# A Mamba, attention and MLP block on one core: inner normalisation factor from the outer variance, probe instructions removed

## The chip, the core and the metric

The kernel runs on one core of one Trainium2 chip. The metric is device time in microseconds, the median of three runs. The engines are TensorE (PE; PEld is its weight load), VectorE (DVE), ScalarE (ACT), GpSimd (POOL) and SyncE (SP, which issues all DMAs here).

## What is computed

32 images of 224 x 224 x 3 are cut into 196 patches of 768 values and projected to C = 192 channels. With a class token and 77 text tokens that makes T = 274 tokens an image. Then, for each image:

```
h = h + mamba_ln(layernorm(h))       # two directions of a selective scan, 384 channels x 16 states
h = h + ffn(layernorm(h))
ffn(x): n = _ln(x) * g + b;  x = x + attention(n)     # 12 heads of 16
        n = _ln(x) * g + b;  return x + mlp(n)        # 192 -> 768 -> 192, gelu
_layernorm(x) = (x - mean) / sqrt(var + 1e-5);  _ln the same with rsqrt, before g and b
```

In the second half of the batch (the "small" images) attention and MLP are gated sums of three variants with fewer channels. The attention's `_ln` works on the result of the outer `_layernorm`: it normalises what has been normalised before.

## The kernel before, in words

Channels lie on the partitions (two halves of 96, CH) and the 274 tokens along the free axis, all in float32. A mean over channels is therefore a TensorE product with a matrix of 1/192 (`mean_w`), and a centring is a product with the identity less that matrix (`centre_w`, built in `front`). The program is written out by hand for each engine; semaphores carry the order.

**The steps.** `program` calls `front`, then `step(b, f, e, a)` once for each image, two of them in the body of a hardware loop, then `finish`. In one step image b goes through its scans, `a` (the next one) is prepared (patch product, outer normalisation, in-projection, convolution, dt), `f` (the one before) has its mixer output normalised and its attention, and `e` (two before) the end of its MLP. A step has 2 x 18 gaps. Each gap holds one of VectorE's three long instructions of a scan unit: L973 (B times dt u), L990 (the scan), L994 (times C). Whatever else an engine has to do is put behind or before these by gap number. TensorE adds up the states into `y_ps` (`ysum_part`, L433), three parts for each unit, ScalarE makes the decays (`exps`, L749) and SP loads B and C rows spread over the partitions (`spread_rows`). VectorE's L973 of a unit waits until TensorE has added up the unit two before.

**The normalisations of f.** Four of them run through the same places: TensorE centres (`f_centre_mm`, L512) at the gaps of `CENTRE_GAPS`, ScalarE squares (L756) into `sq_f`, TensorE takes the mean (`f_var_mm`, L421) at the gaps of `VAR_GAPS`, ScalarE computes `rstd_f` = exp(-0.5 ln(var + eps)) (`rstd`, L760 and L762), and VectorE multiplies the centred values in `f_ps` by it (`scale_by`, L1020):

```
CENTRE_GAPS = (5, 7, 9, 32)      # L287
VAR_GAPS = (6, 8, 10, 33)        # L288
```

Number 0 is the mixer's own (result in `cen`, then `add_mixer` makes `h2`), number 1 the outer one of `h2` (result in `res`, kept for the residual sum), number 2 the inner one of `res` (result in `cen`, then `affine`, L1027, with g and b) and number 3 the one in front of the MLP. The attention follows from gap 11: `qk_mms` (L527) at 11, 17 and 22, `v_mms` at 12, scores from 13 on. Between them stands the preparation of the next image: in gap 8 VectorE centres `xn` (L1015) and ScalarE has the Silu (L777, L778), then squares `xn` (L756 into `xp`); in gap 9 TensorE has `x_proj_mm` and the mean of those squares, ScalarE copies the result to `dt_lo` and `bc_s` (stored to memory and loaded again by `spread_rows`) and makes `rstd_a`; from gap 10 on come the three dt products (`dt_mm`, L495) and VectorE's `dt_max` (L1059).

**The opening and the tail.** `front` waits for the fourteen weight transfers (`s_w`), makes the constants and prepares image 0. Before that wait VectorE, GpSimd, TensorE and ScalarE run a scratch experiment: `scratch` on VectorE (L1218) and on TensorE (L693), nine products on GpSimd (L414), two activations on ScalarE (L932, L933). It writes to buffers that are filled anew later, and VectorE's wait for weights stands behind its end. `finish` runs the whole of f's 36 gaps and five more for the last image, with no scan beside it.

Of the kernel before, what the change touches and what calls it, by code (L numbers as in the profile page):

```python
# [113 lines left out]
def build(nc, patches, txt, tok_w, feat, w_in, inner, x_proj, dt_w, w_out, w_qk, w_v, w_proj,  # L114
          fc1, fc1_b, fc2, gumbel, rows, out):
    with ExitStack() as ctx:
# [77 lines left out]
        p_dve = sem("probe_vector")  # L194
        p_pool = sem("probe_pool")
        p_pe = sem("probe_tensor")
        p_act = sem("probe_scalar")
# [220 lines left out]
        def _(pe):  # L418
# [274 lines left out]
            def scratch():  # L693
                pe.wait_ge(s_cp, 10)
                pe.wait_ge(p_dve, 17)
                for _ in range(2):
                    for r in range(4):
                        rows = slice(32 * r, 32 * r + 32)
                        mm = pe.matmul(f_ps[0:QT, r, 0:T], ident[rows, 0:QT], hid[rows, 0, :], start=True, stop=True)
                for _ in range(3):  # L700
                    for r in range(2):
                        rows = slice(32 * r, 32 * r + 32)
                        mm = pe.matmul(f_ps[0:QT, r, 0:T], ident[rows, 0:QT], hid[rows, 0, :], start=True, stop=True)
                for _ in range(3):
                    for r in range(2):
                        rows = slice(64 * r, 64 * r + 64)
                        mm = pe.matmul(f_ps[0:QT, r, 0:T], ident[rows, 0:QT], hid[rows, 0, :], start=True, stop=True)
                mm.then_inc(p_pe, 1)
# [254 lines left out]
        def _(dve):  # L963
# [254 lines left out]
            def scratch():  # L1218
                u = f_ps[:, 0:3, :].rearrange("p b t -> p (b t)")
                u_in = u[:, 0:4 * T]  # L1220
                u_row = u[:, 4 * T:5 * T]
                a = hid[:, 0:4, :].rearrange("p n t -> p (n t)")
                o = hs[1][:, 0:4, :].rearrange("p n t -> p (n t)")
                dec = decay[1][:, 0:4, :].rearrange("p n t -> p (n t)")
                dve.memset(hid[:, :, :], 0.5).then_inc(p_dve, 1)
                dve.memset(decay[1][:, :, :], 0.5).then_inc(p_dve, 1)
                dve.wait_ge(p_dve, 2)
                dve.tensor_tensor(u_in, a, dec, ALU.mult).then_inc(p_dve, 1)
                dve.wait_ge(p_dve, 3)
                dve.tensor_tensor_scan(o, dec, u_in, 0.0, ALU.mult, ALU.add).then_inc(p_dve, 1)  # L1230
                dve.wait_ge(p_dve, 4)
                dve.tensor_scalar(u_row, hid[:, 0, :], 0.5, None, ALU.mult).then_inc(p_dve, 1)
                dve.wait_ge(p_dve, 5)
                dve.tensor_tensor(u_in.rearrange("p (n t) -> p n t", n=4), hid[:, 0:4, :],
                                  u_row.unsqueeze(1).broadcast_to([128, 4, T]), ALU.mult).then_inc(p_dve, 1)
# [152 lines left out]
```

## Time and profile before

| | us |
|---|---|
| median of 3 runs | 6067.06 |
| the three runs | 6065.94, 6067.06, 6072.43 |
| span of the profiled execution | 6065.1 |
| VectorE busy | 5575.6 (92%) |
| TensorE busy | 5150.6 (85%) |
| ScalarE busy | 3813.9 (63%) |

The profiled execution's own time is its span, 6065.1 us, and the 1 to 2 us around it by which the nearest runs are longer. Before the first L973 of image 0, at 85.87 us, lies the opening; the last scan instruction ends at 5864.6 us, and the tail from there takes 200 us. How to read it: one row stands for one group of instructions or one instruction; "idle before" is time in which that engine stood still just before it, with the instruction that ended the wait. A float32 product appears as two records, so the two products of a mean are "x4".

### The profile page before, as it was taken

The page shows a single profiled execution, that of the slowest core. Times are in us where ns is not written, and L with a number is a line of the kernel's source. Part 1 is how long each engine was busy: PE and PEld are TensorE (multiplying, and loading weights), DVE is VectorE, ACT ScalarE, POOL GpSimd, SP SyncE. Part 2 cuts the span into 40 slices and gives each one's busy share as a digit, 9 for nine tenths or more (in the row PEclk, how much of TensorE's full clock was granted, in tenths as well). Part 3 has the DMA queues.
Part 4 walks back from the last instruction along what each step waited for, and adds up shares of the span by engine and source line. Part 5 has one row for each costly group of instructions (what it writes and reads, how often), then busy time and mean ns, then how long its engine had stood idle before and what let it go on. Part 6 is the DMA issues. An engine that isn't in the chain of part 4 may idle for free.

```text
span 6065.1 us, 74390 instructions
## 1 busy us (share of the span) xinstructions
PE 5150.6 (85%) x22856; PEld 3475.0 (57%) x22856; DVE 5575.6 (92%) x6086; ACT 3813.9 (63%) x9604; POOL 25.4 (0%) x23
## 2 busy tenths in 40 slices
PE   4788888888888888888888889888888888888888
PEld 3555555555555555555555556565556655565554
DVE  7999999999999999999999999999999999999962
ACT  3466666566666566666566676666676667666654
POOL 1000000000000000000000000000000000000000
PEclk8899889888989898888899999898999999999986
DMA  2112112112112112112112112112112112112100
GB/s 84 62 57 64 52 47 67 59 44 66 53 44 66 59 44 66 53 44 66 59 44 66 53 44 66 59 44 65 53 46 67 51 52 65 40 59 66 40 24 2
DMA packets 56938, 327.99 MB, mean 54 GB/s; under 512 B 13245, under 2 KB 15741, under 8 KB 23626
## 3 DMA queue, kind: packets, MB, share of 16 engines
q1 hardware_dynamic: 56490, 322.53, 16.8%
q8 instruction: 218, 3.57, 0.2%
q14 instruction: 230, 1.88, 0.1%
HBM read 313.52 MB, written 8.98 MB: 53 GB/s over the span
## 4 chain that ended last, share of the span: by engine, by line
DVE 41%; PE 28%; issue 23%; ACT 6%; DVEq 1%; ACTq 0%; DMA 0%; POOL 0%; POOLq 0%
DVE hs L990 14%; PE y_ps L433 6%; DVE hs L973 5%; DVE hs L994 4%; DVE neg_max L1099 4%; PE f_ps L546 4%; PE f_ps L597 3%; DVE xc L1053 3%; PE f_ps L608 3%; PE f_ps L512 3%; PE f_ps L503 2%; PE f_ps L558 2%; DVE hid L1109 2%; ACT hid L822 2%; PE a_ps L471 1%
## 5 line engine op out<-in xcount | busy, mean ns | idle before, releaser
L990 DVE TENSOR_TENSOR_SCAN hs<-decay,hs 128x2192 f32<-128x2192 f32 x384 | 1811.1, 4716 | 9.0 <-DVE decay L980 2.2
L433 PE MATMUL y_ps<-hs,ident 128*128 128x274 f32 x5376 | 1643.9, 440 | 80.2 <-DVE hs L998 29.8
L749 ACT ACTIVATE decay<-dt,inner_s 128x273 f32<-128x273 f32 x3072 | 1382.3, 515 | 71.3 <-issue 35.5
L433 PEld LDWEIGHTS y_ps<-hs,ident 128*128 128x128 f32 x5376 | 1091.8, 212 | 407.7 <-issue 113.7
L973 DVE TENSOR_TENSOR hs<-b_rows,dtu 128x2192 f32<-128x2192 f32 x384 | 935.3, 2436 | 63.1 <-PE y_ps L433 38.6
L546 PE MATMUL f_ps<-qk 64*92 64x274 f32 x2304 | 712.0, 448 | 294.2 <-ACT hid L822 275.7
L994 DVE TENSOR_TENSOR hs<-hs,c_rows 128x2192 f32<-128x2192 f32 x384 | 934.7, 2434 | 3.4
L822 ACT ACTIVATE hid<-f_ps,neg_max 92x274 f32<-92x274 f32 x1152 | 543.0, 478 | 357.1 <-DVE neg_max L1099 357.0
L546 PEld LDWEIGHTS f_ps<-qk 64*92 64x92 f32 x2304 | 339.7, 172 | 609.9 <-ACT hid L822 414.4
L839 ACT ACTIVATE hid<-f_ps 92x273 f32<-92x273 f32 (+1 forms) x1152 | 418.1, 394 | 430.3 <-PE f_ps L558 427.3
L558 PE MATMUL f_ps<-ident,hid 92*92 92x92 f32 x3456 | 479.5, 272 | 106.5 <-DVE hid L1109 68.7
L558 PEld LDWEIGHTS f_ps<-ident,hid 92*92 92x92 f32 x3456 | 357.1, 139 | 343.6 <-issue 143.0
L1099 DVE TENSOR_REDUCE neg_max<-f_ps 92x1 f32<-92x274 f32 x1152 | 437.7, 428 | 51.8 <-PE f_ps L546 50.1
L471 PE MATMUL a_ps<-xn,w_in_s 96*128 96x274 f32 x1536 | 452.7, 420 | 8.8 <-ACT xi L772 5.2
L512 PE MATMUL f_ps<-res,centre_w 96*96 96x274 f32 x768 | 242.6, 467 | 197.8 <-DVE res L1077 110.1
L756 ACT ACTIVATE hid<-f_ps 96x548 f32<-96x548 f32 x128 | 79.1, 618 | 461.0 <-PE f_ps L512 461.0
L471 PEld LDWEIGHTS a_ps<-xn,w_in_s 96*128 96x128 f32 x1536 | 296.7, 203 | 88.5 <-issue 15.2
L608 PE MATMUL f_ps<-hid,fc_s 128*96 128x274 f32 x1152 | 300.1, 415 | 52.2 <-ACT hid L860 50.4
L1053 DVE SCALAR_TENSOR_TENSOR xc<-xi,inner_s,xc 128x274 f32<-128x274 f32 x576 | 289.6, 504 | 20.1
L512 PEld LDWEIGHTS f_ps<-res,centre_w 96*96 96x96 f32 x768 | 135.5, 187 | 291.7 <-DVE res L1077 123.9
L608 PEld LDWEIGHTS f_ps<-hid,fc_s 128*96 128x96 f32 x1152 | 195.4, 172 | 146.2 <-ACT hid L860 62.4
L853 ACT ACTIVATE hid<-f_ps,fc_b_s 128x274 f32<-128x274 f32 x384 | 183.4, 489 | 149.0 <-PE f_ps L597 149.0
(133 smaller groups left out, 5903.9 us busy)
## 6 DMA issues: line engine op xcount, KB each, us to landing
b_rows<-bc_rows SPq DMA_DIRECT2D x128, 1096.0 KB, 5.6
c_rows<-bc_rows SPq DMA_DIRECT2D x128, 1096.0 KB, 5.6
xp<-in_patches SPq DMA_DIRECT2D x32, 588.0 KB, 7.6
out<-h SPq DMA_DIRECT2D x32, 205.5 KB, 2.1
bc_rows<-bc_s SPq DMA_DIRECT2D x64, 34.2 KB, 1.5
h<-in_txt SPq DMA_DIRECT2D x32, 57.8 KB, 2.3
w_in_s<-in_w_in SPq DMA_DIRECT2D x1, 1152.0 KB
fc_s<-in_fc SPq DMA_DIRECT2D x2, 576.0 KB
```

The lines of the kernel that those rows point to most:

```text
L433: mm = pe.matmul(y_ps[:, 0:T], ident[:, :], hs[q % 2][:, n, :], start=(q % 2 == 0 and n == 0), stop=(q % 2 == 1 and n == end - 1))
L471: mm = pe.matmul(a_ps[:, j % 2, 0:T], w_in_s[:, i, d, j * 128:(j + 1) * 128], xn[parity(b)][:, i, :], start=(i == 0), stop=(i == 1))
L512: mm = pe.matmul(f_ps[0:CH, o, 0:T], centre_w[:, int(i != o), :], x[:, i, :], start=(i == 0), stop=(i == 1))
L546: pe.matmul(f_ps[0:QT, t, 0:T], qk[rows, hd % 2, QS[t]:QS[t] + QT], qk[rows, 2, :], start=True, stop=True).then_inc(sc_mm, 1)
L558: mm = pe.transpose(f_ps[0:QT, 3 + n % 2, k * QT:(k + 1) * QT], prob[hd % 2][:, t, QS[k]:QS[k] + QT], ident[0:QT, 0:QT])
L608: mm = pe.matmul(f_ps[0:CH, VARIANTS[v][2][i], 0:T], fc2_s[:, ch, i * CH:(i + 1) * CH], hid[:, HC * v + ch, :], start=(ch == 0), stop=(ch ...
L749: e = act.activation(decay[half][:, n, t], dt[d][:, u, t], ACT.Exp, scale=inner_s[:, d, u, s:s + 1])
L822: act.activation(prob[hd % 2][:, t, :], f_ps[0:QT, t, 0:T], ACT.Exp, scale=-1.0, bias=neg_max[:, hd % 2, t:t + 1], accum_out=row_sum[:, hd ...
L973: dve.tensor_tensor(x[:, :, :], states[half][:, :, :], dtu[d][:, u, :].unsqueeze(1).broadcast_to([128, NH, T]), ALU.mult).then_inc(dbu_don ...
L990: dve.tensor_tensor_scan(i, a, i, 0.0, ALU.mult, ALU.add).then_inc(scan_done, 1)
L994: dve.tensor_tensor(x[:, :, :], x[:, :, :], reads[half][:, :, :], ALU.mult)\
L1099: dve.tensor_reduce(neg_max[:, hd % 2, t:t + 1], f_ps[0:QT, t, 0:T], AX_X, ALU.min)\
```

## The change

The inner normalisation (number 2) gets no centring, squares and mean of its own. The outer one's result has mean 0 and variance v / (v + eps), with v the outer variance that already stands in `f_ps` bank 2. Its factor times the outer factor is 1 / sqrt(v (1 + eps) + eps^2). ScalarE computes both factors in gap 8 (`rstd_twice`), the second into `rstd_n`, a row of `hid`, and VectorE multiplies the same centred values twice: by `rstd_f` into `res`, by `rstd_n` into `cen`, and applies the affine. Gaps 9 and 10 keep nothing of it. The semaphore counts follow. The scratch experiment with its four semaphores is taken out on all engines. The attention from gap 11 on stays where it was.

```diff
+        eps2_c = sb("eps2_c", [128, 1])
+        rstd_n = hid[0:CH, 16, :]
...
-        CENTRE_GAPS = (5, 7, 9, 32)
-        VAR_GAPS = (6, 8, 10, 33)
+        CENTRE_GAPS = (5, 7, 32)
+        VAR_GAPS = (6, 8, 33)
...
-            pool.wait_ge(s_cp, 10)
-            pool.wait_ge(p_dve, 7)
-            for n in range(9):
-                wait(pool, p_pool, n)
-                pool.tensor_tensor(hs[1][:, 4:8, :], hid[:, 0:4, :], hid[:, 4:8, :], ALU.mult).then_inc(p_pool, 1)
...
-                    f_centre_mm(*[(res, r_ready, at(f, 1, 1)), (h2, h2_ready, at(f, 1, 1)), (res, f_y, at(f, 4, 2)),
-                                      (res, x3_step, uneven(f, small, 2, 5, 5 if small else 2))][j])
+                    f_centre_mm(*[(res, r_ready, at(f, 1, 1)), (h2, h2_ready, at(f, 1, 1)),
+                                  (res, x3_step, uneven(f, small, 2, 5, 5 if small else 2))][j])
...
-                scratch()
...
+            def rstd_twice(f):
+
+                act.wait_ge(f_var, at(f, 3, 2))
+                act.activation(rstd_f[:, :], f_ps[0:CH, 2, 0:T], ACT.Ln, bias=eps_c[0:CH, 0:1]).then_inc(f_ln, 1)
+                act.activation(rstd_n, f_ps[0:CH, 2, 0:T], ACT.Ln, bias=eps2_c[0:CH, 0:1], scale=1.0 + EPS)\
+                    .then_inc(f_ln, 1)
+                act.wait_ge(f_ln, at(f, 4, 2))
+                act.activation(rstd_f[:, :], rstd_f[:, :], ACT.Exp, scale=-0.5).then_inc(f_rstd, 1)
+                act.wait_ge(f_ln, at(f, 4, 3))
+                act.activation(rstd_n, rstd_n, ACT.Exp, scale=-0.5).then_inc(f_rstd, 1)
...
-                    rstd(f_ps[0:CH, 2, 0:T], rstd_f, f_var, at(f, 4, j + 1), f_ln, at(f, 4, j + 1), f_rstd)
+                    if j == 1:
+                        rstd_twice(f)
+                    else:
+                        rstd(f_ps[0:CH, 2, 0:T], rstd_f, f_var, at(f, 3, j + 1), f_ln, at(f, 4, 2 * j if j else 1), f_rstd)
...
-                act.wait_ge(p_pe, 1)
-                act.activation(hid[0:QT, 9:11, :], f_ps[0:QT, 0:2, 0:T], ACT.Exp, scale=-1.0).then_inc(p_act, 1)
-                act.activation(hid[0:QT, 11:13, :], f_ps[0:QT, 0:2, 0:T], ACT.Exp, scale=-1.0).then_inc(p_act, 1)
...
-                    scale_by((cen, res, cen, cen)[j], f_ps[0:CH, 0:2, 0:T], rstd_f, f_rstd, at(f, 4, j + 1), f_y)
+                    if j == 1:
+                        scale_by(res, f_ps[0:CH, 0:2, 0:T], rstd_f, f_rstd, at(f, 4, 2), f_y)
+                        scale_by(cen, f_ps[0:CH, 0:2, 0:T], rstd_n, f_rstd, at(f, 4, 3), f_y)
+                    else:
+                        scale_by(cen, f_ps[0:CH, 0:2, 0:T], rstd_f, f_rstd, at(f, 4, 2 * j if j else 1), f_y)
                     if j == 0:
                         add_mixer(f)
-                    if j >= 2:
-                        affine(f, j - 2, small)
+                    else:
+                        affine(f, j - 1, small)
...
                 dve.memset(eps_c[:, :], EPS).then_inc(s_c, 1)
+                dve.memset(eps2_c[:, :], EPS * EPS).then_inc(s_c, 1)
...
-                scratch()
                 dve.wait_ge(s_w, 16 * len(LOADS))
```

## Rows read from the trace of the kernel before

**Rows 1.** The page: span, busy us by engine; a DMA issue (last: us to landing).

```profile
span 6065.1 us, 74390 instructions
PE 5150.6 (85%) x22856; PEld 3475.0 (57%) x22856; DVE 5575.6 (92%) x6086; ACT 3813.9 (63%) x9604; POOL 25.4 (0%) x23
...
bc_rows<-bc_s SPq DMA_DIRECT2D x64, 34.2 KB, 1.5
```

**Rows 2.** The waits of VectorE over the whole span, longest first.

```profile
DVE cen L1020 <- ACT rstd_f L762: 98.0, 52, 7.9
DVE hs L973 <- PE y_ps L433: 38.6, 64, 1.2
```

**Rows 3.** Timeline of the opening: start, us, engine, line, what, [idle before].

```profile
48.15 0.61 ACT L933 ACTIVATE hid<-f_ps 92x548 f32<-92x548 f32 x1
48.96 0.23 DVE L1276 TENSOR_TENSOR h<-feat_s 96x1 f32<-96x1 f32 x2 [9.39 <-ACT hid L933]
51.10 5.81 PE L445 MATMUL a_ps<-xp,tok_w_s 128*96 128x196 f32 x24 [3.53 <-DVE bias_sum L1291]
```

**Rows 4.** Opening by stretches: length, busy PE, PEld, DVE, ACT, POOL; PEclk, DMA share, GB/s.

```profile
25.50:26.00 0.50, 0.00 (x0) 0.00 (x0) 0.50 (x1) 0.00 (x0) 0.42 (x1) 1.00 0.04 9
26.00:27.00 1.00, 0.00 (x0) 0.00 (x0) 0.96 (x2) 0.00 (x0) 1.00 (x1) 1.00 0.00 0
```

**Rows 5.** Timeline, step at 1127.6 us, gaps 8 to 12; L973 of first and last such step.

```profile
287.40 2.44 DVE L973 TENSOR_TENSOR hs<-b_rows,dtu 128x2192 f32<-128x2192 f32 x1 [0.35 <-PE y_ps L433]
...
1168.68 0.43 ACT L762 ACTIVATE rstd_f<-rstd_f 96x274 f32<-96x274 f32 x1
...
1170.99 0.72 DVE L1020 TENSOR_TENSOR res<-f_ps,rstd_f 96x548 f32<-96x548 f32 x1
...
1171.62 0.71 DVE L1015 TENSOR_TENSOR xn<-h,a_ps 96x548 f32<-96x548 f32 x1
...
1171.76 2.09 PE L512 MATMUL f_ps<-res,centre_w 96*96 96x274 f32 x8 [0.74 <-DVE res L1020]
...
1173.41 0.66 ACT L756 ACTIVATE xp<-xn 96x548 f32<-96x548 f32 x1
...
1175.31 1.17 PE L421 MATMUL a_ps<-xp,mean_w 96*96 96x274 f32 x4
...
1181.06 0.75 DVE L1027 TENSOR_SCALAR cen<-cen,feat_s 96x274 f32<-96x274 f32 x2
...
1181.86 2.12 PE L527 MATMUL f_ps<-cen,w_qk_s 96*128 96x274 f32 x8 [0.82 <-DVE cen L1027]
...
1184.29 1.09 PE L433 MATMUL y_ps<-hs,ident 128*128 128x274 f32 x4
...
1185.51 2.44 DVE L973 TENSOR_TENSOR hs<-b_rows,dtu 128x2192 f32<-128x2192 f32 x1 [0.36 <-PE y_ps L433]
...
5569.80 2.44 DVE L973 TENSOR_TENSOR hs<-b_rows,dtu 128x2192 f32<-128x2192 f32 x1 [0.35 <-PE y_ps L433]
```

**Rows 6.** Two stretches of 15 and 10 us, as in rows 4: gaps 9 to 11; the tail.

```profile
1171.00:1186.00 15.00, 13.28 (x56) 9.21 (x56) 14.47 (x14) 12.47 (x26) 0.00 (x0) 1.00 0.01 3
5910.00:5920.00 10.00, 6.18 (x13) 3.14 (x13) 1.94 (x4) 1.54 (x3) 0.00 (x0) 0.50 0.00 0
```

**Rows 7.** Timeline of the tail, the last image's inner normalisation.

```profile
5909.74 0.72 DVE L1020 TENSOR_TENSOR res<-f_ps,rstd_f 96x548 f32<-96x548 f32 x1 [7.90 <-ACT rstd_f L762]
...
5910.52 3.97 PE L512 MATMUL f_ps<-res,centre_w 96*96 96x274 f32 x8 [1.80 <-DVE res L1020]
...
5918.36 0.72 DVE L1020 TENSOR_TENSOR cen<-f_ps,rstd_f 96x548 f32<-96x548 f32 x1 [7.90 <-ACT rstd_f L762]
```

**Rows 8.** ScalarE's groups by line and form: busy us, mean ns | idle before.

```profile
L760 ACT ACTIVATE rstd_f<-f_ps,eps_c 96x274 f32<-96x274 f32 x128 | 62.2, 486 | 254.7 <-PE f_ps L421 254.2
```

**Rows 9.** Stretches, as in rows 4: two steps that follow each other.

```profile
5141.81:5324.73 182.92, 162.61 (x742) 109.91 (x742) 174.41 (x193) 124.62 (x312) 0.00 (x0) 0.93 0.18 56
5324.73:5510.49 185.76, 160.93 (x729) 108.81 (x727) 174.43 (x192) 121.14 (x304) 0.00 (x0) 0.91 0.17 54
```

More of the change, by code:

```diff
@@ L193, in build @@
         s_x = sem("patches_loaded")
[L194 to L197, printed above, removed]
         s_txt = [sem(f"txt_loaded{i}") for i in range(2)]
@@ L276, in build @@
                  (fc1_s, fc1), (fc1_b_s, fc1_b), (fc2_s, fc2), (gate, gumbel)]
-        CONSTS = 20
+        CONSTS = 21
         PAIRED = (0, 5, 11)
@@ L516, in f_var_mm @@
             def f_var_mm(f, j):
-                pe.wait_ge(f_sq, at(f, 4, j + 1))
+                pe.wait_ge(f_sq, at(f, 3, j + 1))
                 mean_mm(f_ps[:, 2, :], sq_f, f_var)
@@ L691, in step @@
                         fronts(b, d, a, gap)
[L693 to L708, printed above, removed]
             def front():
-                scratch()
                 pe.wait_ge(s_w, 16 * len(LOADS))
@@ L878, in fine_late @@
                     j = CENTRE_GAPS.index(gap)
-                    squares(f_ps[0:CH, 0:2, 0:T], sq_f, f_cen, at(f, 4, j + 1), f_sq)
+                    squares(f_ps[0:CH, 0:2, 0:T], sq_f, f_cen, at(f, 3, j + 1), f_sq)
                 if gap in QK_GAPS[1:]:
@@ L1216, in step @@
                         fronts(b, d, a, gap)
[L1218 to L1235, printed above, removed]
-                dve.wait_ge(p_dve, 6)
-                dve.tensor_tensor_scan(o, dec, u_in, 0.0, ALU.mult, ALU.add).then_inc(p_dve, 1)
-                dve.wait_ge(p_pool, 1)
-                dve.wait_ge(p_dve, 7)
-                dve.tensor_tensor_scan(o, dec, u_in, 0.0, ALU.mult, ALU.add).then_inc(p_dve, 1)
-                dve.wait_ge(p_dve, 8)
-                dve.tensor_tensor(u_in.rearrange("p (n t) -> p n t", n=4), hid[:, 0:4, :],
-                                  u_row.unsqueeze(1).broadcast_to([128, 4, T]), ALU.mult).then_inc(p_dve, 1)
-                dve.wait_ge(p_dve, 9)
-                dve.tensor_tensor_scan(o, dec, u_in, 0.0, ALU.mult, ALU.add).then_inc(p_dve, 1)
-                dve.wait_ge(p_dve, 10)
-                dve.scalar_tensor_tensor(out=decay[1][:, 4, :], in0=u_row, scalar=0.5, in1=hid[:, 9, :],
-                                         op0=ALU.mult, op1=ALU.add).then_inc(p_dve, 1)
-                dve.tensor_reduce(neg_max[:, 0, 0:2], f_ps[0:QT, 0:2, 0:T], AX_X, ALU.min).then_inc(p_dve, 1)
-                dve.wait_ge(p_dve, 12)
-                dve.tensor_scalar(u_row, hid[:, 0, :], 0.5, None, ALU.mult).then_inc(p_dve, 1)
-                dve.wait_ge(p_dve, 13)
-                dve.tensor_tensor(u_row, hid[:, 0, :], hid[:, 1, :], ALU.mult).then_inc(p_dve, 1)
-                dve.wait_ge(p_dve, 14)
-                dve.tensor_tensor(decay[1][:, 5, :], hid[:, 0, :], hid[:, 1, :], ALU.mult).then_inc(p_dve, 1)
-                dve.wait_ge(p_dve, 15)
-                dve.tensor_tensor(u_in, a, dec, ALU.mult).then_inc(p_dve, 1)
-                dve.wait_ge(p_dve, 16)
-                dve.tensor_tensor_scan(o, dec, u_in, 0.0, ALU.mult, ALU.add).then_inc(p_dve, 1)
-                dve.wait_ge(p_pool, 9)
-                dve.wait_ge(p_dve, 17)
-                dve.wait_ge(p_act, 2)
@@ L1281, in front @@
                 dve.memset(gate[2 * C // 6:CH, 2:3], 0.0).then_inc(s_c, 1)
-                dve.wait_ge(s_c, 12)
+                dve.wait_ge(s_c, 13)
                 dve.tensor_reduce(gate_sum[:, 0:1], gate[:, 0:3], AX_X, ALU.add).then_inc(s_c, 1)
                 dve.tensor_copy(gate_sum[:, 1:2], gate[:, 0:1]).then_inc(s_c, 1)
-                dve.wait_ge(s_c, 14)
+                dve.wait_ge(s_c, 15)
                 dve.wait_ge(s_cp, 10)
```

## The prediction

> **What bounds the kernel now.** I read the page first, for the shares: VectorE is busy in 5575.6 of 6065.1 us, 92% [rows 1]. So the other engines count only where VectorE waits for them. Next I read who makes VectorE wait [rows 2]: 98.0 us for ScalarE's `rstd_f` (the normalisation factor), 38.6 before L973 for the sums in `y_ps`. Against a gain of 1% (60 us) these are small sums, so each has to be placed. Then came the timeline of the opening [rows 3] and the DMA share beside it [rows 4]; one step of the loop [rows 5, 6]; and the tail, where the last image's attention runs with no scan to hide it [rows 7]. A step is one image, 36 gaps, some 183 us [rows 9]. The inner normalisation stands in gaps 9 and 10, once a step, and once more in the tail.
>
> **The opening, the scratch experiment out.** VectorE's first useful instruction, L1276 at 48.96 us, waits for ScalarE's second probe activation (from 48.15 on) [rows 3]. Its other wait is for the weights. In the stretch 25.50 to 26.00 us the DMA engines are busy in 0.04 of the time and the packets trickle out at 9 GB/s [rows 4]. So without the probes L1276 starts near 26.0 us: 48.96 - 26.0 = 23.0 us gained. Bounds: the transfers end no earlier than 25.5 (gain 23.5), and their completion may be seen late, up to 1.5 us (the smallest transfer of the loop takes that from issue to landing [rows 1]; gain 21.5). One thing works against it. TensorE has just run its probe products when it starts the patch products (L445, 5.81 us for 24 records) [rows 3]; without them it may start at the low clock. The same kind of work, a centring, took 2.09 us at a granted clock of 1.00 and 3.97 at 0.50 [rows 5, 7], so 1.9 x 5.81 - 5.81, some 5 us, at worst. I take 23, between 16.5 and 23.5. SP issues the loads as before, GpSimd's nine products had nobody behind them, and the one new memset lies under the loads.
>
> **The loop, TensorE's share.** Each image loses one centring (four products) and one mean (two products). In gap 9 the centring takes 2.09 us, and a mean (that of the next image's squares, of the same form) 1.17 [rows 5]. ScalarE loses one Square, 0.66 us on the same form; its four Ln (486 ns [rows 8]) and four Exp (0.43 us) stay four each. VectorE loses no instruction: the four L1020 products remain, and the affine too; the second of them and the affine (0.72 + 0.75 us) move from gap 10 to gap 8. With VectorE 92% busy, the loop can gain only where VectorE waits for this.
>
> In the step at 1127.6 us that place is visible. `cen` is scaled in gap 10 without a wait. The qk products start at 1181.86 after TensorE waited 0.82 us for the affine, then come a dt product and the last `y_ps` part at 1184.29, and VectorE's L973 waits for that: 0.36 us [rows 5]. That wait is 0.35 to 0.36 us in 30 of the 31 steps that have it (first and last of the 30 in [rows 5]), somewhat longer in the 31st. Now the qk products find `cen` ready since gap 8. TensorE is spared the 0.82 us and the mean's 1.17, 2.0 us in sum. The centring's 2.09 us are not gained in full, since what follows waits for ScalarE (below). 2.0 us cover 0.36 with 1.6 to spare. So the loop gains 31 x 0.355 = 11 us, hardly more: the next thing late is VectorE itself. From both sides: nothing (0), if something else ends that wait; 11 is the whole of it.
>
> **What the change adds in gap 8.** ScalarE computes two logarithms and two exponentials there. `rstd_f` is ready 0.5 us later (one Ln of 486 ns in front of its Exp). VectorE reads it at 1170.99, the Exp ended at 1168.68 + 0.43 = 1169.11 [rows 5]: 1.9 us of slack, 1.4 left. The second factor comes 0.4 us after the first, still before VectorE is there. Behind the pair ScalarE's queue holds the Silu, then the Square of the next image's `xn`: 0.9 us later, from 1173.41 to 1174.3. VectorE's `xn` centring, behind the moved 1.47 us, ends at 1171.62 + 0.71 + 1.47 = 1173.8, so the Square does not wait. TensorE's mean of those squares started at 1175.31 behind the removed centring and now starts near 1175.0: no loss. The copy of B and C to `bc_s` is 0.9 us later, its store to memory too; the loads behind it in SP's queue wait for the L973 at 1185.51. I cost all of this at nothing; its cover is the 1.4 us on `rstd_f` and the 0.5 us on `xn`. If both were gone, 0.5 to 1 us a step, at most 31 us.
>
> **The tail.** No scan runs there. The third `rstd_f` chain stands bare: `res` is scaled at 5909.74, `cen` at 5918.36 [rows 7]. After the change `res` is scaled at about 5910.2 (one Ln more in front) and `cen` right behind it, at 5910.9: 5918.36 - 5910.9 = 7.5 us. This is at clock 0.50; what follows starts that much earlier and is a chain of waits all through, so the 7.5 us reach the end. Bounds 4.5 (with centring and mean at the high clock, 3 us less to save) and 8.
>
> **Sum.** 23.0 + 11.0 + 7.5 = 41.5 us. The profiled execution: span 6065.1 us; the runs gave 6065.94 to 6072.43, median 6067.06, so 1 to 2 us lie around the span. 6067.1 - 41.5 = **6025.5 us**.
>
> **Where the clock enters.** The profile shows steps with the same VectorE work, 174.41 and 174.43 us, that last 182.92 and 185.76 us, in turns [rows 9]. Their granted clocks are 0.93 and 0.91. The difference, 2.8 us, is waiting for the MLP's products at the end of a step and the start of the next, and depends on whether a stretch at half clock falls there. Work that is taken out moves all those stretches. The trace has ten such long steps. If they became short (10 x 2.8), the loop would gain 28 us more; if as many short ones became long, it would lose as much. No row says which, so I take nothing, and keep 28 us either way for the range.
>
> **The rule that speaks against the change.** In the 15 us that hold gaps 9 to 11 TensorE is busy in 13.28 and its clock is granted at 1.00, 2.4 GHz [rows 6]; around 5910 us, where it waits between short bursts (6.18 of 10 us), the grant is 0.50, 1.2 GHz [rows 6]. The change takes 3.3 us of products out of the first stretch, which leaves 10.0 of 15. The Trainium skill, "TensorE: Matmul & The Clock Gate", section "HAM oscillation — how this bites in real kernels", warns that pauses between bursts throttle the clock, and by it the freed pauses could halve the clock just here; the two stretches of this trace fit that rule, and it is the first rival.
>
> **Rivals.**
> A, slower: TensorE's clock falls in gaps 9 to 11. w us of its remaining 10.0 us run at half clock and take w longer. The change gives 2.0 us of room, so a step changes by w - 2.0, and 31 steps by 31 x (w - 2.0), against 30.5 gained outside the loop. It decides from w = 3.0 on; with w = 4, two fifths of the stretch, it is +31.5 us, 6099. For it: [rows 6]. Against: two thirds of the stretch stay busy, and the pauses are 1 to 1.5 us.
> B, better: the half-clock stretches move away from the MLP: 6067 - 41.5 - 28 = 5998 [rows 9].
> C, little: they move onto it in the steps that were short, and 28 us are given back, or somewhat more: 6054 to 6065.
> D, the probes were hidden anyway: L1276 would wait for the weights until about 49 us. No packets run in 26 to 27 us [rows 4], so this needs a late completion that nothing shows. Then 6067 - 18.5 = 6048.5.
> E, the wait at L973 stays, ended by other work of TensorE: 6067 - 30.5 = 6036, inside the range.
>
> **How the numbers follow.** Forecast, E and the small errors around them (6005 to 6045): 0.63. B and what lies about it: 0.16. D: 0.03. C: 0.12. A: 0.06. A measurement of this kernel tells 0.2%, 12 us, from no change. Faster by more than that is all below 6055: forecast, B, D and some of C, 0.87. Same (6055 to 6079): most of C, 0.08. Slower: the larger part of A, 0.05. The range takes in B with a few us below it, for the bounds of the terms, and above it reaches to where C begins: 5990 to 6054. About 2 in 10 stay outside: most of C, A, and the far end of B.
>
> **What would show it.** In the changed profile: L1276 at 26 us with DMA as its releaser; no wait before the L973 that follows the first dt maximum; two L1020 in a row in gap 8, without a wait; in the tail 1 us between `res` and `cen`. VectorE's busy time falls only by its probe instructions, some 33 us. Wrong would be: `rstd_f` waits in gap 8, a granted clock under 1.00 in gaps 9 to 12, or waits for the MLP's products that change by more than 20 us in sum.

## The result, and the profile after

| | before | changed |
|---|---|---|
| median (lowest to highest) | 6068.52 us (6065.94 to 6072.43, 4 runs) | 6039.75 us (6037.95 to 6045.02, 4 runs) |
| span of the profiled execution | 6065.1 us | 6036.2 us |

The ratio is 0.9955, with a 95% interval of 0.9941 to 0.9969: faster, by 28.8 us where 41.5 was forecast. The page of the changed kernel:

```profile
span 6036.2 us, 73387 instructions
PE 5058.8 (84%) x22432; PEld 3415.9 (57%) x22432; DVE 5541.1 (92%) x6070; ACT 3785.6 (63%) x9570; POOL 1.9 (0%) x14
```

VectorE is busy 34.5 us less than in [rows 1] and TensorE 91.8 us less; 28.9 us of that reached the span. To place them, both executions are cut at VectorE's first instruction of step 0, of steps 1, 17 and 31, by their times in the timeline. The lengths in us (experiments e1 to e9, told below, are cut the same way):

| | start to step 0 | steps 1 to 16 | steps 17 to 30 | steps 0 to 30 | step 31 and end | span |
|---|---|---|---|---|---|---|
| before | 85.9 | 2894.2 | 2566.3 | 5605.6 | 373.7 | 6065.1 |
| changed | 63.9 | 2896.0 | 2565.8 | 5605.7 | 366.5 | 6036.2 |
| forecast difference | -23.0 | | | -11.0 | -7.5 | -41.5 |
| measured difference | -22.0 | +1.8 | -0.5 | +0.1 | -7.2 | -28.9 |

The opening and the tail did what they were to do. The loop gave nothing. Each part has its rows. The timeline of the changed kernel's opening, VectorE and then TensorE (start, us, engine, line, what, [idle before]):

```profile
27.02 0.23 DVE L1220 TENSOR_TENSOR h<-feat_s 96x1 f32<-96x1 f32 x2 [24.84 <-DMA gate<-in_gumbel]
...
29.15 5.72 PE L438 MATMUL a_ps<-xp,tok_w_s 128*96 128x196 f32 x24 [29.15 <-DVE bias_sum L1235]
```

What waited for a probe at 48.96 us [rows 3] now waits for the weights' last transfer until 27.02. The patch products take 5.72 us, against 5.81 with probe products ahead of them.

The timeline of the changed kernel in step 4, gap 8, where the second factor was put:

```profile
966.27 0.48 ACT L779 ACTIVATE rstd_f<-f_ps,eps_c 96x274 f32<-96x274 f32 x1 [2.86 <-PE f_ps L414]
966.65 0.47 ACT L780 ACTIVATE hid<-f_ps,eps_c 96x274 f32<-96x274 f32 x1
...
967.02 0.42 ACT L783 ACTIVATE rstd_f<-rstd_f 96x274 f32<-96x274 f32 x1
...
967.35 0.42 ACT L785 ACTIVATE hid<-hid 96x274 f32<-96x274 f32 x1
...
969.09 0.72 DVE L1006 TENSOR_TENSOR res<-f_ps,rstd_f 96x548 f32<-96x548 f32 x1
969.73 0.72 DVE L1006 TENSOR_TENSOR cen<-f_ps,hid 96x548 f32<-96x548 f32 x1
```

The two L1006 products follow each other and none of them waits: the first factor is ready at 967.44, VectorE asks for it at 969.09, a slack of 1.65 us (1.4 forecast). So nothing was lost in gap 8. The tail, the same four activations without a scan beside them:

```profile
5888.22 0.42 ACT L783 ACTIVATE rstd_f<-rstd_f 96x274 f32<-96x274 f32 x1
...
5888.67 0.72 DVE L1006 TENSOR_TENSOR res<-f_ps,rstd_f 96x548 f32<-96x548 f32 x1 [8.13 <-ACT rstd_f L783]
5889.31 0.71 DVE L1006 TENSOR_TENSOR cen<-f_ps,hid 96x548 f32<-96x548 f32 x1
```

0.64 us lie between `res` and `cen`, where it was 8.62 [rows 7]; `res` itself waits 8.13 instead of 7.90. Now VectorE's waits over the whole span of the changed kernel (engine, what, who ended it: us, times, longest):

```profile
DVE neg_max L1085 <- PE f_ps L539: 57.1, 50, 8.3
...
DVE h L1220 <- DMA gate<-in_gumbel: 24.8, 1, 24.8
DVE hs L959 <- issue: 23.0, 16, 2.0
DVE hs L976 <- issue: 19.0, 6, 3.8
DVE hs L959 <- PE y_ps L426: 18.4, 29, 1.2
```

and the same view of the kernel before, the lines that [rows 2] leaves out:

```profile
DVE neg_max L1099 <- PE f_ps L546: 50.1, 32, 8.2
...
DVE hs L973 <- issue: 22.9, 11, 2.8
```

The wait for `y_ps` that carried the loop's term did go: 38.6 us [rows 2] became 18.4, and none is left in gap 12 of any step. But a line stands there that the kernel before does not have: six waits in front of the scan, 19.0 us, that no semaphore ended ("issue"). The changed kernel's timeline shows where the first of them is:

```profile
923.14 2.44 DVE L959 TENSOR_TENSOR hs<-b_rows,dtu 128x2192 f32<-128x2192 f32 x1 [1.96 <-issue]
925.53 0.07 DVE L966 MEMSET decay<- 128x8 f32 x1
929.35 4.72 DVE L976 TENSOR_TENSOR_SCAN hs<-decay,hs 128x2192 f32<-128x2192 f32 x1 [3.75 <-issue]
```

and the same place in the kernel before:

```profile
946.60 2.44 DVE L973 TENSOR_TENSOR hs<-b_rows,dtu 128x2192 f32<-128x2192 f32 x1 [2.23 <-issue]
949.00 0.07 DVE L980 MEMSET decay<- 128x8 f32 x1
949.23 4.72 DVE L990 TENSOR_TENSOR_SCAN hs<-decay,hs 128x2192 f32<-128x2192 f32 x1 [0.17 <-DVE decay L980]
```

This is the first instruction of a new turn of the loop that runs two steps per turn. Both kernels wait some 2 us at the jump back. Only the changed one waits a second time, two instructions of work later, at steps 5, 7, 9, 11, 13 and 15. `neg_max` waits 7.0 us more as well. These two are what the experiments had to explain.

### The profile page after: what moved, and what is told of

Read it like the earlier page. It is cut to its first block, busy times and chain, and to the rows that moved or that the text cites. A ratio compares the mean times of both kernels' runs of the same rounds, so it can differ in the third digit from the quotient of the medians.

```text
span 6036.2 us, 73387 instructions
## 1 busy us (share of the span) xinstructions
PE 5058.8 (84%) x22432; PEld 3415.9 (57%) x22432; DVE 5541.1 (92%) x6070; ACT 3785.6 (63%) x9570; POOL 1.9 (0%) x14
## 4 chain that ended last, share of the span: by engine, by line
DVE 43%; PE 27%; issue 23%; ACT 6%; DVEq 1%; DMA 0%; ACTq 0%; SPq 0%; POOL 0%; POOLq 0%
DVE hs L976 15%; DVE hs L959 6%; PE y_ps L426 6%; DVE hs L980 5%; PE f_ps L539 5%; DVE neg_max L1085 4%; PE f_ps L590 3%; DVE xc L1039 3%; PE f_ps L505 3%; PE f_ps L601 2%; PE f_ps L496 2%; PE f_ps L551 2%; DVE hid L1095 2%; ACT hid L808 2%; PE a_ps L464 1%
## 5 line engine op out<-in xcount | busy, mean ns | idle before, releaser
L539 PE MATMUL f_ps<-qk 64*92 64x274 f32 x2304 | 738.4, 462 | 320.3 <-ACT hid L808 301.5
L959 DVE TENSOR_TENSOR hs<-b_rows,dtu 128x2192 f32<-128x2192 f32 x384 | 934.9, 2435 | 43.0 <-issue 23.0
L539 PEld LDWEIGHTS f_ps<-qk 64*92 64x92 f32 x2304 | 354.5, 178 | 641.6 <-ACT hid L808 429.0
L731 ACT ACTIVATE hid<-f_ps 96x548 f32<-96x548 f32 x96 | 59.8, 623 | 479.6 <-PE f_ps L505 479.6
L505 PE MATMUL f_ps<-res,centre_w 96*96 96x274 f32 x512 | 179.8, 508 | 189.1 <-DVE res L1063 127.3
L839 ACT ACTIVATE hid<-f_ps,fc_b_s 128x274 f32<-128x274 f32 x384 | 183.2, 489 | 142.9 <-PE f_ps L590 142.9
L601 PEld LDWEIGHTS f_ps<-hid,fc_s 128*96 128x96 f32 x1152 | 194.3, 171 | 136.7 <-ACT hid L846 53.2
L590 PE MATMUL f_ps<-cen,fc_s 96*128 96x274 f32 (+2 forms) x960 | 263.9, 422 | 2.6 <-DVE cen L1013 2.6
```

The lines of the kernel that those rows point to most:

```text
L539: pe.matmul(f_ps[0:QT, t, 0:T], qk[rows, hd % 2, QS[t]:QS[t] + QT], qk[rows, 2, :], start=True, stop=True).then_inc(sc_mm, 1)
L601: mm = pe.matmul(f_ps[0:CH, VARIANTS[v][2][i], 0:T], fc2_s[:, ch, i * CH:(i + 1) * CH], hid[:, HC * v + ch, :], start=(ch == 0), stop=(ch ...
L959: dve.tensor_tensor(x[:, :, :], states[half][:, :, :], dtu[d][:, u, :].unsqueeze(1).broadcast_to([128, NH, T]), ALU.mult).then_inc(dbu_don ...
```

## Experiments

Every run is compared with runs of the kernel before on the same chip. Their medians were 6066.65 us (22 runs, e1 to e4), 6066.56 (9, e5 to e7) and 6068.35 (9, e8 and e9).

### First experiments: which half of the change, or where VectorE's program lies

Theory P: VectorE fetches its program in blocks, and 19 instructions fewer in front of the loop put a block's edge right behind the loop's head. Rival N: the new order in gap 8 makes the waits.

**e1**, the changed kernel with 19 one-element writes put where the probe instructions were:

```diff
                 dve.memset(dt_lo[:, :], 1.0).then_inc(s_c, 1)
+                for n in range(19):
+                    dve.memset(pad_c[:, n:n + 1], 0.0)
```

> The changed kernel with 19 more VectorE instructions (one-element memsets into a buffer of their own) in the opening, under the wait for the weights, as many as the removed probes were more than the added memset. The work is the same. Theory P (position): VectorE's 2.8 to 3.8 us before its scan just behind the loop's jump (six times, 19 us, 'issue') come from where the loop's first instructions lie in the fetched blocks; with 19 instructions in front they lie as in the kernel before, the six waits are gone, the loop is 18 us shorter: 6021 us against 6039.8 of the changed kernel, ratio to before 0.992. Rival N (normalisation): the moved work itself makes those waits (ScalarE's decays or the queue), then padding changes nothing: 6040 us, ratio 0.9955. Rival C (clock): the waits are there or not by chance of the half-clock stretches: within 6 us of 6040, the waits still 'issue'.

**e2**, the kernel before, with the scratch experiment out and nothing else changed:

```diff
-                scratch()
```

(on VectorE, TensorE and GpSimd, and the probe activations of ScalarE)

> The kernel before, with only the scratch experiment out (20 VectorE instructions less in front of the loop, no memset more). Normalisation as before. Theory P: the waits before the scan behind the first loop's jump are there, some 18 us, though nothing in the normalisation changed; the L973 wait at gap 12 stays; opening 22 us shorter: 6068.5 - 22 + 18 = 6065 us, ratio 0.999. Rival N: no such waits, 6068.5 - 22 = 6046.5 us, ratio 0.9964.

**e3**, the kernel before with the new normalisation alone, the scratch experiment left in (the diff shown above without its `scratch` lines).

> The kernel before, with only the normalisation changed; the scratch experiment stays (VectorE has one instruction more in front of the loop). Theory P: no wait before the scan behind the jump; the tail gains 7.5 us and the loop what the removed wait at gap 12 is worth, between 0 and 11 us less what comes back at gaps 18 and 32: 6068.5 - 7.5 - 5 = 6056 us, ratio 0.998. Rival N: the 18 us of waits are there, and it is 6068.5 - 7.5 + 13 = 6074 us, ratio 1.001.

**e4**, e1 with 256 such writes instead of 19.

> The changed kernel with 256 more VectorE instructions in the opening instead of 19; at 60 ns at most each they end before the weights are there. Theory P with the block of 256 instructions that the Trainium skill gives (Advanced Engine Details and Errata, ISA Cache): the loop's head lies in its block as in the changed kernel, so the six waits of about 3 us before the scan are back, 6040 us, 18 us over the kernel with 19. If the block had another size, or any shift would do: no such waits, 6021 us. Rival N: 6040 us here and with 19.

| | median (range, runs) | ratio, 95% | start to step 0 | steps 0 to 30 | end | span | waits at the scan behind the jump |
|---|---|---|---|---|---|---|---|
| e1 | 6028.74 (6024.99 to 6030.68, 5) | 0.9936, 0.9922 to 0.9949 | 66.2 | 5596.1 | 366.6 | 6028.9 | none |
| e2 | 6054.74 (6049.09 to 6059.56, 11) | 0.9982, 0.9973 to 0.9991 | 62.8 | 5620.1 | 373.7 | 6056.6 | six, 18.3 us |
| e3 | 6051.83 (6048.97 to 6054.84, 11) | 0.9976, 0.9967 to 0.9985 | 86.2 | 5596.1 | 366.5 | 6048.8 | none |
| e4 | 6043.14 (6038.67 to 6048.85, 5) | 0.9965, 0.9952 to 0.9978 | 63.9 | 5606.4 | 366.5 | 6036.8 | six, 17.8 us |

The answer rests on one line. In e1's waits of VectorE that end by "issue" only the head of the loop is left:

```profile
DVE hs L960 <- issue: 22.4, 11, 2.5
```

e2 has the head and the scan:

```profile
DVE hs L943 <- issue: 21.7, 11, 2.1
DVE hs L960 <- issue: 18.3, 6, 3.6
```

and so has e4:

```profile
DVE hs L960 <- issue: 24.4, 17, 2.2
DVE hs L977 <- issue: 17.8, 6, 3.4
```

(In e1 and e4 L960 is the product at the loop's head and L977 the scan; in e2 L960 is the scan.) The place behind the jump in e1, to be held against the changed kernel's above:

```profile
926.93 2.44 DVE L960 TENSOR_TENSOR hs<-b_rows,dtu 128x2192 f32<-128x2192 f32 x1 [2.53 <-issue]
929.33 0.07 DVE L967 MEMSET decay<- 128x8 f32 x1
929.56 4.72 DVE L977 TENSOR_TENSOR_SCAN hs<-decay,hs 128x2192 f32<-128x2192 f32 x1 [0.17 <-DVE decay L967]
```

In size theory P missed: it gave 18 us to the padding, and e1 is 11.0 us faster than the changed kernel; e2 lies midway between what the two theories gave. What decides is the waits. Rival N falls from both sides: e2 has the old normalisation and the waits, e3 and e1 have the new one and no waits. What counts is how many instructions VectorE has in front of the loop (19 fewer in the changed kernel, 20 fewer in e2): 19 put back take the waits away, and 256 bring them again. The Trainium skill, "Advanced Engine Details and Errata", section "ISA Cache", gives engines other than TensorE two lines of 16 KB, 256 instructions each. By that rule only the count modulo 256 should matter, and that a shift of 256 gives the six waits again agrees with it, though smaller blocks that divide 256 would agree as well. That the waits are a fetch is an inference from this: the trace shows no fetch. The second two-step loop (steps 19 to 30) shows the same dependence on the count: the changed kernel has five more "issue" waits of 0.3 us in gap 30 of steps 22 to 30 (they are in L959's sixteen) and e4, 256 instructions on, has six, while e1, e2 and e3 have none. The tile that e1 and e4 write also moves other tiles in memory, but that is not the cause: before and e2 have the same tiles, the changed kernel and e3 too, and only one of each pair has the waits.

The two effects can be told apart. In the loop the new normalisation is worth 9.5 us (e3 against before), and so is e1 against before. The changed kernel loses 9.6 us against e1, so the loop's +0.1 is -9.5 from the normalisation and +9.6 from where the program lies. Taking out the scratch experiment alone costs the loop 14.5 us (e2), 4.9 more than that. Each of these lengths is from one profiled execution, and such differences lie within what the runs of one kernel vary by: e2's profiled execution was 3.7 us above its median, e4's 4.5 below. The waits at the scan are 17.8 to 19.0 us in sum; the rest of them was taken out of other waits, since TensorE and ScalarE went on meanwhile.

### Second experiments: does the half clock take time back, and what does the opening stand on

All three are made on e1, 6028.74 us.

**e5**, six products that nobody reads in gap 13, where TensorE has less to do since the change:

```diff
+                if gap == 13:
+                    for _ in range(6):
+                        pe.matmul(f_ps[0:CH, 4, 0:T], centre_w[:, 0, :], w_in_s[:, 0, 0, 0:T], start=True, stop=True)
```

> Base of comparison: the changed kernel with the 19 small writes in VectorE's opening (6028.7 us, span 6028.9, steps 1 to 16 2885.7 us, steps 17 to 30 2565.6 us). Edit: in gap 13 of every step TensorE gets six more products (64 wide) into a bank that nothing reads there, in the place where it has lain idle since the normalisation became shorter. They compute nothing that is used. Theory K (TensorE's clock now falls in the earlier, emptier gap 13, the first rows of the attention start at the half clock, and that is why the 0.36 us taken out of each step came back): the granted clock of gaps 14 and 15 is higher, VectorE's wait for f_ps in front of neg_max goes from 58.9 us to 50 or less, steps 17 to 30 lose about 5 us, the whole run is about 6021 us. Rival (the clock is not what took it back, or six products are too few to hold it): 6029 us within 3, the wait unchanged. Second rival (the products delay real ones behind them in TensorE's queue): 6035 us or more.

**e6**, the time taken out of gap 12 put back as work of VectorE:

```diff
+                if gap == 12:
+                    dve.memset(more_c[:, :], 0.0)
```

> Same base (6028.7 us). Edit: in every step, in gap 12, VectorE writes 340 columns that nobody reads, about 0.35 us, so the time that the new normalisation took out of that gap is put back as busy time. Theory additive (a time on VectorE's chain costs what it lasts): steps 17 to 30 go from 2565.6 to 2570.6 us (14 x 0.36), steps 1 to 16 by 5.7, the whole run to about 6040 us. Theory absorbed (something else sets the length of the step from gap 13 on, so that 0.36 us either way is taken up by the waits behind it, which is why removing it gained 0.7 us in 14 steps): steps 17 to 30 stay within 1.5 us of 2565.6 and VectorE's waits for TensorE in gaps 18 and 29 shrink by what was added; the whole run stays within 4 us of 6028.7. The added instruction moves the loop's body in VectorE's program by one instruction per step, so if six waits of 3 us come back in front of the scan behind the jump, they are told apart from this.

**e7**, the weights in two lots with a semaphore each:

```diff
-        LOADS = [(tok_w_s, tok_w), (feat_s, feat), (w_in_s, w_in), (inner_s, inner), (x_proj_s, x_proj),
-                 (dt_w_s[0:RANK + 1, :, :], dt_w), (w_out_s, w_out), (w_qk_s, w_qk), (w_v_s, w_v), (w_proj_s, w_proj),
-                 (fc1_s, fc1), (fc1_b_s, fc1_b), (fc2_s, fc2), (gate, gumbel)]
+        LOADS = [(tok_w_s, tok_w), (feat_s, feat), (gate, gumbel), (w_in_s, w_in), (inner_s, inner),
+                 (x_proj_s, x_proj), (dt_w_s[0:RANK + 1, :, :], dt_w)]
+        LATE = [(w_out_s, w_out), (w_qk_s, w_qk), (w_v_s, w_v), (w_proj_s, w_proj),
+                (fc1_s, fc1), (fc1_b_s, fc1_b), (fc2_s, fc2)]
...
+                if first(b):
+                    pe.wait_ge(s_late, 16 * len(LATE))
```

> Same base (6028.7 us; opening up to the first step 66.2 us, its VectorE waits for the weights until 28.7 us). Edit: the weights come in two lots, each with a semaphore of its own: what the opening and the first half of a step need first, then w_out, w_qk, w_v, w_proj, fc1, fc1_b and fc2, for which TensorE and ScalarE wait at the first step's start. Theory D (the opening stands on the queue of the weights' transfers, whose last one lands at 25 to 29 us whatever else the opening does): the wait for gate ends near 15 to 18 us, the opening lasts 54 to 58 us, the whole run is 6017 to 6021 us. Rival (the first step or the patch products wait for something else by then, such as the input's own transfer, TensorE's start or the late lot): the opening loses under 3 us, or step 0 gets longer by what the opening lost, and the run stays near 6028.

| | median (range) | ratio, 95% | start to step 0 | steps 1 to 16 | steps 17 to 30 | steps 0 to 30 | span |
|---|---|---|---|---|---|---|---|
| e1 | 6028.74 | | 66.2 | 2885.7 | 2565.6 | 5596.1 | 6028.9 |
| e5 | 6023.95 (6021.36 to 6028.52) | 0.9931, 0.9918 to 0.9945 | 61.8 | 2884.3 | 2564.1 | 5593.2 | 6022.2 |
| e6 | 6030.61 (6027.26 to 6035.90) | 0.9944, 0.9931 to 0.9958 | 62.4 | 2890.5 | 2563.6 | 5599.1 | 6028.3 |
| e7 | 6018.66 (6015.79 to 6019.48) | 0.9922, 0.9908 to 0.9935 | 51.8 | 2884.2 | 2566.4 | 5595.7 | 6014.0 |

**e5: the clock comes back, the gain hardly.** Three views by stretches of 2 us from the start of gap 13 in step 10 (columns as in [rows 4]: read the busy PE and the granted clock). The kernel before:

```profile
1916.92:1918.92 2.00, 2.00 (x10) 1.30 (x9) 2.00 (x2) 1.19 (x3) 0.00 (x0) 1.00 0.92 276
...
1920.92:1922.92 2.00, 0.29 (x1) 0.23 (x2) 2.00 (x5) 0.92 (x4) 0.00 (x0) 1.00 0.00 0
1922.92:1924.92 2.00, 2.00 (x9) 1.12 (x8) 1.86 (x4) 1.42 (x6) 0.00 (x0) 0.99 0.00 0
```

e1, with the new normalisation:

```profile
1891.46:1893.46 2.00, 1.07 (x5) 0.55 (x3) 2.00 (x2) 0.00 (x0) 0.00 (x0) 1.00 0.80 276
...
1895.46:1897.46 2.00, 0.28 (x1) 0.29 (x2) 2.00 (x5) 0.92 (x4) 0.00 (x0) 0.58 0.00 0
1897.46:1899.46 2.00, 2.00 (x5) 1.18 (x5) 1.86 (x4) 1.42 (x6) 0.00 (x0) 0.50 0.00 0
```

e5, with the idle products:

```profile
1886.99:1888.99 2.00, 2.00 (x10) 1.52 (x9) 2.00 (x2) 0.00 (x0) 0.00 (x0) 1.00 0.81 289
...
1890.99:1892.99 2.00, 0.29 (x1) 0.23 (x2) 2.00 (x5) 0.92 (x4) 0.00 (x0) 1.00 0.00 0
1892.99:1894.99 2.00, 2.00 (x9) 1.05 (x8) 1.86 (x4) 1.42 (x6) 0.00 (x0) 0.94 0.00 0
```

TensorE was busy 2.00 of the first 2 us before, 1.07 in e1, and the clock then falls to half (1.2 GHz) some 3.5 us earlier: in the fourth stretch, where the attention's first products run, nine of them fit before and five in e1. The idle products restore both. And VectorE's waits follow. e1's:

```profile
DVE neg_max L1086 <- PE f_ps L540: 58.9, 55, 8.5
DVE yg L994 <- PE y_ps L427: 48.9, 22, 18.7
```

The same two in e5:

```profile
DVE yg L997 <- PE y_ps L427: 65.0, 30, 20.3
...
DVE neg_max L1089 <- PE f_ps L540: 51.4, 32, 8.1
```

The 7.5 us that `neg_max` no longer waits are more than made up by the wait of `yg` for `y_ps`, which grew by 16.1, most of it in gap 32 near the MLP; other waits shrank, and the loop gained 2.9 us, not 8. The opening, whose weights happened to land earlier, is 4.4 us shorter. The medians differ by 4.8 us, and the intervals of the two ratios overlap, so no gain in time is shown. The low clock did not only move elsewhere: over steps 0 to 30 the grant was 0.92 where e1 has 0.90, some 195 us less at half clock (949 against 1143). That this is worth so little says that VectorE waits for TensorE in few of the half-clock stretches.

**e6: absorbed in one half of the loop, not in the other.** L1158 took 342 ns each step, and steps 17 to 30 did not grow by 4.8 us but shrank by 2.0. Steps 1 to 16 grew by 4.8 (5.5 added), and the run by 1.9. Two steps in the middle of the second half, in the view by stretches (length, PE, PEld, DVE, ACT, POOL, PEclk), first in the kernel before:

```profile
4404.58:4773.21 368.63, 324.52 (x1470) 219.11 (x1469) 348.81 (x386) 245.79 (x615) 0.00 (x0) 0.92 0.17 55
```

e1:

```profile
4375.44:4744.10 368.66, 319.00 (x1446) 215.91 (x1445) 348.87 (x385) 244.24 (x613) 0.00 (x0) 0.91 0.17 55
```

e6:

```profile
4374.66:4743.10 368.44, 316.30 (x1446) 213.52 (x1445) 348.81 (x387) 244.95 (x613) 0.00 (x0) 0.92 0.18 55
```

Three kernels, with a wait of 0.36 us a step in gap 12, without it, or with 0.34 us of work in its place, and the two steps last 368.4 to 368.7 us in all of them (in the changed kernel 368.6). Most of the difference is taken up at one place, gap 18; its rows come after e9.

**e7: the opening stood on the queue of the weights.** VectorE's first useful instruction:

```profile
14.76 0.23 DVE L1231 TENSOR_TENSOR h<-feat_s 96x1 f32<-96x1 f32 x2 [12.32 <-DMA dt_w_s<-in_dt_w]
```

The wait ends 14.0 us earlier than in e1, the opening is 14.4 us shorter (51.8 us, 54 to 58 expected), and step 0 stays at 145 us, so the late lot is in time. The medians differ by 10.1 us. The 4 us between these two are within what the landing of the last weight varies by: it came at 24.5 to 28.7 us in the seven profiles of this study with one lot and no probes, and latest in e1's.

### Third experiments: a larger dose, and the two gains together

**e8**, e1 with four times the work in gap 12:

```diff
+                if gap == 12:
+                    for n in range(2):
+                        dve.tensor_reduce(more_c[0:CH, n:n + 1], w_in_s[:, 0, n, 0:600], AX_X, ALU.add)
```

> Base: the changed kernel with 19 small writes in VectorE's opening (e1: 6028.7 us, steps 1 to 16 2885.7 us, steps 17 to 30 2565.6 us). Edit: in gap 12 of every step VectorE also sums 600 columns of a weight tile twice into a tile that nobody reads, about 1.5 us a step, four to five times what the new normalisation took out of that gap. e6 had 0.34 us there and gained nothing and lost nothing in steps 17 to 30 (2563.6 us). Theory additive beyond the slack (the waits behind gap 12 can take up only what they hold, about 0.5 us in gaps 18, 29 and 3, so most of 1.5 us shows): steps 17 to 30 grow by 12 to 21 us, the whole run is 6055 to 6075 us. Theory locked (the two steps' length is held by the pattern of TensorE's half-clock stretches, and it goes on absorbing): steps 17 to 30 grow by under 7 us, and a pair of steps stays at 368.6 us or jumps to another fixed length.

**e9**, e5 and e7 in one kernel.

> Edit: e5 and e7 together on e1 (six idle TensorE products in gap 13, and the weights in two lots). If the two are independent: opening 51 to 53 us as in e7 (51.8), loop 5593 as in e5, tail 367, the span near 6012 us and the run 6013 to 6017 us, the fastest of all. Rival (e5's gain of 4.8 us over e1 was mostly its opening, which was 4.4 us shorter by chance of when the weights landed, and its loop gained only 2.9 us): no faster than e7 by more than 3 us, 6016 to 6019 us. If the loop's clock pattern falls otherwise because the loop starts 10 us earlier, the loop is 5596 to 5600 and the run is level with e7.

| | median (range) | ratio, 95% | start to step 0 | steps 1 to 16 | steps 17 to 30 | steps 0 to 30 | span |
|---|---|---|---|---|---|---|---|
| e8 | 6100.51 (6096.61 to 6103.29) | 1.0051, 1.0038 to 1.0065 | 64.2 | 2909.4 | 2611.2 | 5665.0 | 6095.8 |
| e9 | 6015.14 (6007.25 to 6016.75) | 0.9908, 0.9893 to 0.9923 | 52.3 | 2884.4 | 2564.0 | 5593.3 | 6012.7 |

e8 added 1.45 us a step, 20.3 us over steps 17 to 30, and these grew by 45.6. Both theories miss: the additive one was 12 to 21 us, the locked one under 7, right only in that the pair of steps went to another length. The pair in e8 (368.66 in e1):

```profile
4418.47:4793.94 375.47, 323.88 (x1446) 218.43 (x1445) 352.13 (x390) 244.67 (x613) 0.00 (x0) 0.89 0.17 54
```

It is 6.8 us longer for 2.9 us of work, and the clock is 0.89 where it was 0.91. VectorE's waits in this pair, e8's lines that e1 lacks or has at 0.5 us:

```profile
DVE row_inv L1094 <- ACT hid L810: 2.1, 2, 1.1
...
DVE neg_max L1087 <- PE f_ps L541: 1.9, 4, 0.5
```

These are 3.5 us more, all in the attention's first part. Over steps 17 to 30 the same two waits grew from 5.4 to 26.8 us, which is most of the 25 us lost beyond what was added. The clock agrees: in step 22 TensorE ran at half clock for one stretch of 23.9 us ahead of gap 18, where e1 has 13.7 and 3.4 us. That the longer half-clock stretch makes the waits is argued from this; no run held the clock still.

e9 is the fastest kernel of the study, 53.2 us below the kernel before. Its two gains stand side by side in its parts (52.3 as e7, 5593.3 as e5). Its median is 3.5 us below e7's; the intervals of the two ratios overlap, so whether the filling is worth its products on top of e7 stays open.

### Where in a step the time is gained and given back

The experiments above compare whole steps. The same traces, cut inside the steps at VectorE's product that opens a gap, show where the differences arise (us, sums over the steps named; gaps 21 to 26 differ by 0.0 everywhere):

| | gaps 0 to 5 | 6 to 11 | 12 to 14 | 15 to 20 | 27 to 29 | 30 to 35 |
|---|---|---|---|---|---|---|
| e3 less before, steps 1 to 16 | -0.8 | -7.8 | -0.2 | +8.6 | -8.6 | +0.3 |
| e3 less before, steps 17 to 30 | +1.1 | -6.3 | -0.2 | +5.2 | +1.6 | -2.1 |
| e6 less e1, steps 1 to 16 | +2.1 | +1.2 | +4.9 | -3.3 | -5.9 | +5.7 |
| e6 less e1, steps 17 to 30 | +1.7 | +0.6 | +4.3 | -7.1 | -1.7 | +0.2 |
| e8 less e1, steps 17 to 30 | +2.3 | +0.5 | +19.2 | +26.2 | -2.9 | +0.2 |

The change itself lies in gaps 6 to 11. It gains 14.1 us there, the removed waits among them, and 13.8 come back in gaps 15 to 20, in both halves of the loop. Step 22 shows how, at gap 18. The kernel before, whose step begins at 4035.93:

```profile
4126.72 2.43 DVE L973 TENSOR_TENSOR hs<-b_rows,dtu 128x2192 f32<-128x2192 f32 x1
4129.09 0.43 DVE L1099 TENSOR_REDUCE neg_max<-f_ps 92x1 f32<-92x274 f32 x1
...
4129.47 0.90 DVE L1099 TENSOR_REDUCE neg_max<-f_ps 92x1 f32<-92x274 f32 x2
```

and e3, whose step begins at 4026.85:

```profile
4117.21 2.43 DVE L989 TENSOR_TENSOR hs<-b_rows,dtu 128x2192 f32<-128x2192 f32 x1
...
4119.88 1.36 DVE L1115 TENSOR_REDUCE neg_max<-f_ps 92x1 f32<-92x274 f32 x3 [0.22 <-PE f_ps L548]
```

VectorE reaches gap 18 at 90.36 us into the step instead of 90.79, 0.43 earlier, and then waits for TensorE's scores; the scan behind the row maxima begins 0.05 us earlier. (Part of the wait hides in the busy time: the three row maxima take 1.36 us here, and 1.12 in the same step of e6, where their scores are ready.) In steps 17 to 30 these waits at `neg_max` went from 0.4 us to 4.3. In e6 they are 0.4 again, against 4.2 in e1: the work that was added used up the wait. TensorE is late there behind a stretch of low clock. In all eleven profiles, 341 steps in sum, `neg_max` waits in gap 18 in each step in which the granted clock was below 1.00 at some time in the 4 us ahead of that gap, and in no other. In the kernel before that is so in 5 of steps 1 to 16 and in all of steps 17 to 30.

## Why the prediction was right in sign and 13 us too hopeful

- **The opening, 23.0 forecast, 22.0 measured.** Right. The term took the releaser from the DMA share in [rows 4]; the last weight landed at 27.0 instead of 26.0. The feared low clock for the patch products (up to 5 us) did not come: 5.72 us against 5.81. That D (the probes hidden anyway) was wrong is settled by the 27.02 row and by e2, which starts step 0 at 62.8 us.
- **The tail, 7.5 forecast, 7.2 measured.** Right, and for the reason given: 8.62 us between `res` and `cen` became 0.64, and `res` waits only 0.23 us longer.
- **Gap 8, costed at nothing.** Right: no wait at either L1006.
- **The loop, a gain of 11.0 forecast, none measured (+0.1).** The step that failed is "31 x 0.355 = 11 us", with its reason "the next thing late is VectorE itself". The waits of 0.355 us went in all 31 steps. But the next thing late was TensorE again, with the scores of gap 18 above all, and by gap 21 what gaps 6 to 11 had gained was given back, 13.8 of 14.1 us in e3. That the loop of e3 is still 9.5 us shorter, close to the 11 forecast, is luck: it comes from gaps 27 to 29 of steps 1 to 16 (8.6 us, of which 6.0 are a wait of L973 for `y_ps` that the forecast never looked at), and in steps 17 to 30, where 5 us were to go, 0.7 went. Second, the forecast asked only what the probes cost while they ran. They were also 19 instructions in front of a loop. Without them each turn of that loop waited 3 us more at its first scan, and the loop lost 9.6 us. Nothing in the forecast, neither a term nor a rival, covers that.
- **The number.** That the whole lies inside the range, 13 us from the forecast, rests on the opening and the tail. In the loop 9.5 us gained and 9.6 lost happened to cancel. Rival E's number, 6036, is the nearest to the measured 6039.75, but its reason is wrong: the wait at L973 did not stay.
- **"Where the clock enters", 28 us either way.** No such swing came: steps 21 to 30 still alternate, 183.2 and 185.4 us.
- **Rival A (the clock falls in gaps 9 to 11).** It fell, but in gap 13, and cost `neg_max` 7.0 us of waits, not w = 4 us a step. The rule that the prediction takes from the Trainium skill, "TensorE: Matmul & The Clock Gate", section "HAM oscillation — how this bites in real kernels", pointed at a real thing here, with a price too small to decide the sign. 4 us into gap 13 the grant is 0.58 in e1, where before it was 1.00.

**What stays open.** Why the wait of L973 for `y_ps` in gaps 27 to 29 shrank is not shown. Nor is why the half-clock stretches fall where they do: no run held the clock still, so that they make TensorE late rests on their standing together in the 341 steps. That the waits behind the jump are instruction fetches rests on their coming and going with the count of instructions alone.

## What to carry to other kernels

An instruction taken out ahead of a hardware loop is not free of the loop: compare the "issue" waits of the loop's first instructions in both profiles, and if new ones stand there, put padding in front and look again (19 writes of 59 ns bought 11 us here). Before costing a removed wait at its full length, follow the same step onward to the next place where the engine meets the same partner, and see what slack is left there; or put work in at the place, a small and a large dose, since they need not have the same sign. Split a load on whose semaphore the opening stands before tuning inside the loop: the two lots of e7 took 14 us off the opening and 10 us off the median for one semaphore.

## What was not expected

- A jump back costs VectorE some 2 us in every turn (22.9 us in 11 waits before), and a second wait of 2.7 to 3.8 us comes two instructions of work behind it when VectorE's program ahead is 19 or 20 instructions shorter, or 237 longer (e4).
- VectorE's work of 0.34 us a step cost nothing over steps 17 to 30 (though 4.8 us over steps 1 to 16), and of 1.45 us a step cost 45.6 us over steps 17 to 30, where 20.3 were added.
- Six products that compute nothing kept TensorE's clock at 1.00 for about 3.5 us longer and took 7.5 us of waits away, and the loop gained 2.9 us of it.
- In steps 17 to 30 the 0.36 us that a step gained in gap 12 were given back some 30 us later, at the row maxima of gap 18, which had met TensorE just in time before.
